# Packed small inputs, a first block in four pieces, and products of a cleared tile at the start

**Trace summary.** The page is one execution under the profiler, slowest core; times in us unless marked ns, Lnnn a source line. Parts: engine busy times, 40 slices in busy tenths (PEclk is TensorE's granted clock), DMA queues, the critical chain, the costliest instruction groups (busy, mean ns, idle before and its releaser), DMA issues.

```text
span 1769.3 us, 19425 instructions
## 1 busy us (share of the span) xinstructions
PE 1741.7 (98%) x7736; PEld 1399.1 (79%) x7736; DVE 1226.3 (69%) x1266; ACT 933.5 (53%) x1184; POOL 0.2 (0%) x4
## 2 busy tenths in 40 slices
PE   6999999999999999999999999999999999999998
PEld 2557778888888888888888888888888888888886
DVE  4999889875585545655475457554588666889986
ACT  0223445745555445654475446554565455667775
POOL 0000000000000000000000000000000000000000
PEclk9999999999999999999999999999999999999999
DMA  9756456545574546565565557364665567998994
GB/s 360 319 205 261 176 200 252 220 145 213 193 307 169 212 167 252 186 229 194 200 262 200 198 206 289 139 246 183 219 249 222 214 231 290 386 376 334 375 391 159
DMA packets 66954, 425.81 MB, mean 241 GB/s; under 512 B 7984, under 2 KB 13872, under 8 KB 15920
## 3 DMA queue, kind: packets, MB, share of 16 engines
q1 hardware_dynamic: 59616, 421.55, 62.8%
q10 hardware_dynamic: 7248, 3.02, 0.6%
HBM read 422.45 MB, written 2.10 MB: 240 GB/s over the span
## 4 chain that ended last, share of the span: by engine, by line
PE 96%; DMA 1%; ACTq 1%; DVE 0%; ACT 0%; issue 0%
PE ps_main L992 18%; PE ps_main L993 18%; PE ps_main L991 18%; PE ps_part L991 9%; PE ps_part L993 9%; PE ps_part L992 9%; PE ps_main L997 6%; PE ps_rows L1007 4%; DMA rb_b<-in_b 1%; ACTq L739 1%; PE ps_h L1001 1%; PE ps_h L1003 1%; PE ps_h L1002 1%; PE ps_h L991 0%; PE ps_h L1021 0%; PE ps_h L993 0%
## 5 line engine op out<-in xcount | busy, mean ns | idle before, releaser
L981 DVE TENSOR_TENSOR pool<-land,pool 128x2048 fp32r<-128x2048 f32 x362 | 823.0, 2287 | 316.8 <-ACT pool L667 274.5
L667 ACT CAST pool<-land 128x2048 fp32r<-128x2048 f32 x298 | 568.7, 1912 | 344.6 <-PE ps_part L993 182.9
L991 PE MATMUL ps_main<-pool,x_hi 128*128 128x512 f32 x1416 | 557.9, 394 | 0.0
L993 PE MATMUL ps_main<-pool,x_lo 128*128 128x512 f32 x1416 | 551.6, 390 | 0.0
L992 PE MATMUL ps_main<-pool,x_hi 128*128 128x512 f32 x1416 | 551.4, 389 | 0.0
L991 PEld LDWEIGHTS ps_main<-pool,x_hi 128*128 128x128 f32 x1416 | 266.0, 188 | 55.7 <-issue 1.4
L992 PEld LDWEIGHTS ps_main<-pool,x_hi 128*128 128x128 f32 x1416 | 266.0, 188 | 55.6 <-issue 1.7
L993 PEld LDWEIGHTS ps_main<-pool,x_lo 128*128 128x128 f32 x1416 | 265.8, 188 | 55.5
L991 PE MATMUL ps_part<-pool,x_hi 128*128 128x512 f32 x712 | 282.5, 397 | 0.7 <-DVE x_lo L923 0.7
L993 PE MATMUL ps_part<-pool,x_lo 128*128 128x512 f32 x712 | 277.4, 390 | 0.0
L992 PE MATMUL ps_part<-pool,x_hi 128*128 128x512 f32 x712 | 277.3, 389 | 0.0
(11 more groups left out here) (121 smaller groups left out, 869.7 us busy)
## 6 DMA issues: line engine op xcount, KB each, us to landing
land<-in_at SPq DMA_DIRECT2D x334, 1024.0 KB, 4.9
land<-in_a SPq DMA_DIRECT2D x64, 1024.0 KB, 7.1
x_res<-in_x SPq DMA_DIRECT2D x8, 256.0 KB, 13.6
out<-h ACTq DMA_DIRECT2D x8, 256.0 KB, 13.7
agg<-in_xt SPq DMA_DIRECT2D x4, 256.0 KB, 9.5
h<-in_xt SPq DMA_DIRECT2D x4, 256.0 KB, 6.9
w_uv_W<-in_uv_W ACTq DMA_DIRECT2D x3, 64.0 KB, 13.5
w_vu_W<-in_vu_W ACTq DMA_DIRECT2D x3, 64.0 KB, 16.8
```

Of the source, the lines that this page charges most:

```text
L667: nc.scalar.copy(pool[:, HI[v], :], loaded(v)).then_inc(act_groups, 1)
L981: nc.vector.tensor_tensor(pool[:, RAW[v], :], loaded(v), pool[:, HI[v], :].bitcast(F32), ALU.subtract).then_inc(lo_done, 1)
L991: nc.tensor.matmul(bank[:, :], tile(hi, jt), block_hi, start=t.first and j == 0, stop=False)
L993: return nc.tensor.matmul(bank[:, :], tile(lo, jt), block_hi, start=False, stop=t.final and j == GJ - 1)
```

**Starting point.**

| what | before |
|---|---|
| median of 3 runs | 1770.45 us (1769.38 to 1770.53) |
| the profiled execution, its own time | 1771.07 us |
| its span in the profile | 1769.3 us |
| TensorE matmul busy (PE) | 1741.7 us, 98% |
| TensorE weight loads (PEld) | 1399.1 us, 79% |
| VectorE (DVE) | 1226.3 us, 69% |
| ScalarE (ACT) | 933.5 us, 53% |
| DMA | 425.81 MB, mean 241 GB/s |

**Task.**

```python
x = _layernorm(x + relu((inv_deg * A_prime @ x) @ W.T + b))   # A_prime = a*adj + (1-a) on the diagonal
x = _layernorm(x + x @ W_self + (adj @ x / deg) @ W_neigh)
u, v = x, v_node_feats
for _ in range(3):
    v = _mlp(adj @ u, uv_W1, uv_b1, uv_W2, uv_b2, uv_W3, uv_b3)
    u = _mlp(adj @ v, vu_W1, vu_b1, vu_W2, vu_b2, vu_W3, vu_b3)
x = _layernorm(x + v)
x = _layernorm(x + (adj / deg) @ x @ W_in + (adj.T / deg_t) @ x @ W_out)
```

**Patch.** The small inputs are packed on the host into two arrays. `first` (128 x 257: `W_t`, the first bias, `alpha`) is loaded behind block 0, `later` (128 x 1542: all other tables) behind block 8, both from SyncE's queue. Block 0 is loaded in four pieces with a semaphore each. The loads of `xt` for the residual mix move: row 0's behind block 3 (it was block 2), each other row's from block 2 of its own row to block 6 of the row before. TensorE first makes 32 products of a cleared 128 x 128 tile. The wait for the constants leaves the first `deg` step; the first `turn` step waits for `later`, the first `rows` step for `first`.

```diff
+BLANKS = 32
...
                 blocks = a_blocks if vis.p == NPROD - 1 else at_blocks
-                sp.dma_start(land[:, RAW[v], :], blocks[vis.row, vis.g]).then_inc(raw_in[RAW[v]], 16)
-                if vis.p == 0 and v % NG == 2:
-                    row = vis.row
+                if v:
+                    sp.dma_start(land[:, RAW[v], :], blocks[vis.row, vis.g]).then_inc(raw_in[RAW[v]], 16)
+                else:
+                    for j in range(GJ):
+                        piece = slice(j * CH, (j + 1) * CH)
+                        sp.dma_start(land[:, RAW[v], piece], blocks[vis.row, vis.g][:, piece]).then_inc(first_in[j], 16)
+                    sp.dma_start(first_t[:, :], small_first).then_inc(small_first_in, 16)
+                if v == NG:
+                    sp.dma_start(later_t[:, :], small_later).then_inc(small_later_in, 16)
+                if v == 3 or vis.p == 0 and v % NG == 6 and vis.row < NCH - 1:
+                    row = 0 if v == 3 else vis.row + 1
                     if row >= 2:
                         sp.wait_ge(mix_ready, row - 1)
                     sp.dma_start(xt_in[row % 2][:, :], chunk(xt, row)).then_inc(xt_landed[row % 2], 16)
...
-            small = [(w[k], mats[k]) for k in mats] + [(ident, ident_d)]
-            small += [(col_bias[k], cols[k].rearrange("(p a) -> p a", a=1)) for k in cols]
-            small += [(row_bias[k], rows[k].rearrange("(a f) -> a f", a=1).to_broadcast([P, P])) for k in rows]
-            act.dma_start(alpha_t[:, :], alpha.rearrange("(a f) -> a f", a=1).to_broadcast([P, 1])).then_inc(alpha_in, 16)
-            for dst, src in small:
-                act.dma_start(dst[:, :], src).then_inc(consts_in, 16)
...
+            nc.vector.memset(tile(pre, 0), 0.0).then_inc(blank, 1)
             nc.vector.memset(eps_t[:, :], EPS)
             nc.vector.memset(ones[:, :], 1.0)
-            dve.wait_ge(alpha_in, 16)
+            dve.wait_ge(small_first_in, 16)
...
                 if step == "deg":
-                    if row == 0:
-                        pe.wait_ge(consts_in, n_const)
                     pe.wait_ge(folded, row + 1)
...
                 if step == "turn":
+                    if e == NCH:
+                        pe.wait_ge(small_later_in, 16)
...
                     if kind == DIFF:
+                        if row == 0:
+                            pe.wait_ge(small_first_in, 16)
...
+            pe.wait_ge(blank, 1)
+            for _ in range(BLANKS):
+                nc.tensor.matmul(tile(ps_h3, 0), tile(pre, 0), tile(pre, 0), start=True, stop=True)
             for what, *which in PLAN.order["PE"]:
...
                     if not vis.split:
-                        wait_landed(pe, t.v)
+                        if t.v:
+                            wait_landed(pe, t.v)
...
                 for j in range(2 * half, 2 * half + 2):
+                    if t.v == 0:
+                        pe.wait_ge(first_in[j], 16)
                     last = product(bank, t, j)
```

More of the change, by code:

```diff
@@ L441 @@
 RAW, HI = PLAN.raw_buf, PLAN.hi_buf
-LOADED = {v: sum(RAW[i] == RAW[v] for i in range(v + 1)) for v in RAW}
+LOADED = {v: sum(RAW[i] == RAW[v] for i in range(1, v + 1)) for v in RAW}
 SPLITS = {v: i for i, v in enumerate(PLAN.splits)}
@@ L467, in count, with tile_of, adj_resnorm @@
     return sum(KIND[p] in kinds for p, _ in CHUNKS[:e])
-def adj_resnorm(nc, x, xt, at_blocks, a_blocks, mats, rows, cols, alpha, ident_d, out):
+def tile_of(t, i):
+    return t[:, i * P:(i + 1) * P]
+def adj_resnorm(nc, x, xt, at_blocks, a_blocks, small_first, small_later, out):
     with ExitStack() as ctx:
@@ L520, in adj_resnorm @@
         ones = sb("ones", [P, 1])
-        alpha_t = sb("alpha_t", [P, 1])
         one_less = sb("one_less", [P, 1])
[L523 to L533, removed]
+        first_t, first_r = both("first_t", FIRST_WIDTH)
+        later_t, later_r = both("later_t", LATER_WIDTH)
+        bias_t, alpha_t = tile_of(first_t, 1), first_t[:, 2 * P:]
+        w = {"W_t": tile_of(first_t, 0)}
+        w |= {name: tile_of(later_t, i) for i, name in enumerate(LATER)}
+        w_lo = {name: tile_of(later_r, i) for i, name in enumerate(LAYERS)}
+        w_lo[KEPT] = sb("w_lo_" + KEPT, [P, P], F32R)[:, :]
+        w_hi = {name: sb("w_hi_" + name, [P, P], F32R) for name in LAYERS}
+        ident, bias3_t = w["ident"], w["b3"]
+        cols_at = P * len(LATER)
+        col_bias = {name: later_t[:, cols_at + i:cols_at + i + 1] for i, name in enumerate(COLS)}
         ps_main = [psum(f"ps_main{i}", [P, CH]) for i in range(BANKS)]
@@ L540, in adj_resnorm @@
         xt_landed = [sem(f"xt_landed{i}") for i in range(2)]
-        alpha_in = sem("alpha_in")
-        consts_in = sem("consts_in")
+        blank = sem("blank")
+        first_in = [sem(f"first_in{j}") for j in range(GJ)]
+        small_first_in = sem("small_first_in")
+        small_later_in = sem("small_later_in")
         raw_in = [sem(f"raw_in{i}") for i in range(BUFS)]
@@ L585, in adj_resnorm @@
         stored = [sem(f"stored{i}") for i in range(2)]
-        n_const = 16 * (len(mats) + len(cols) + len(rows) + 1)
         def source(p):
@@ L613, in wait_landed @@
         def wait_landed(eng, v):
-            eng.wait_ge(raw_in[RAW[v]], 16 * LOADED[v])
+            if v:
+                eng.wait_ge(raw_in[RAW[v]], 16 * LOADED[v])
+            else:
+                for j in range(GJ):
+                    eng.wait_ge(first_in[j], 16)
         def loaded(v):
@@ L696, in epilogue @@
                     new = ps_h2[:, :] if p == 2 else agg[:, :]
-                    bias = col_bias[tag(p) + "_b1"][:, :]
+                    bias = col_bias[tag(p) + "_b1"]
                     nc.scalar.activation(h1_hi[:, :], new, ACT.Prelu, bias=bias, alpha=SLOPE)
@@ L706, in epilogue @@
                             act.wait_ge(rows_done, e)
-                    bias = col_bias[tag(p) + "_b2"][:, :]
+                    bias = col_bias[tag(p) + "_b2"]
                     if KIND[p] in HIDDEN_KINDS:
@@ L714, in epilogue @@
                     nc.scalar.activation(h3[:, :], ps_h3[:, :], ACT.Prelu,
-                                         bias=col_bias[tag(p) + "_b3"][:, :], alpha=SLOPE).then_inc(h3_ready, 1)
+                                         bias=col_bias[tag(p) + "_b3"], alpha=SLOPE).then_inc(h3_ready, 1)
                 if step == "std":
@@ L807, in epilogue @@
                         dve.wait_ge(rows_done, e)
-                    nc.vector.scalar_tensor_tensor(h1[:, :], main_bank(p, row)[:, :], alpha_t[:, :], x_mix[:, :],
+                    nc.vector.scalar_tensor_tensor(h1[:, :], main_bank(p, row)[:, :], alpha_t, x_mix[:, :],
                                                    ALU.mult, ALU.add).then_inc(agg_done, 1)
@@ L842, in epilogue @@
                     nc.vector.tensor_copy(row_sum[:, QT * row:QT * row + QT], ps_h2[:, :QT])
-                    nc.vector.tensor_scalar(deg_mix[:, :], ps_h2[:, :QT], alpha_t[:, :], one_less[:, :],
+                    nc.vector.tensor_scalar(deg_mix[:, :], ps_h2[:, :QT], alpha_t, one_less[:, :],
                                             ALU.mult, ALU.add).then_inc(deg_step, 1)
@@ L863, in epilogue @@
                             last = nc.vector.scalar_tensor_tensor(tile(pre, q), tile(ps_rows, q), inv_diff[:, q:q + 1],
-                                                                  row_bias["b"][:, :], ALU.mult, ALU.add)
+                                                                  bias_t, ALU.mult, ALU.add)
                         last.then_inc(rows_read, 1)
@@ L877, in epilogue @@
                     elif kind == MLP_NORM:
-                        b3 = row_bias["b3"]
                         nc.vector.tensor_tensor(pre[:, :].rearrange("p (q f) -> p q f", q=QT),
                                                 ps_rows[:, :].rearrange("p (q f) -> p q f", q=QT),
-                                                b3[:, :].rearrange("p (a f) -> p a f", a=1).to_broadcast([P, QT, P]),
+                                                bias3_t.rearrange("p (a f) -> p a f", a=1).to_broadcast([P, QT, P]),
                                                 ALU.add).then_inc(rows_read, 1)
@@ L938, in split_weights @@
                 for name in LAYERS:
-                    last = nc.vector.tensor_copy(w_hi[name][:, :], w[name][:, :])
+                    last = nc.vector.tensor_copy(w_hi[name][:, :], w[name])
                 last.then_inc(weights_hi, 1)
@@ L942, in split_weights @@
                 for name in LAYERS:
-                    last = nc.vector.tensor_tensor(w_lo[name][:, :], w[name][:, :], w_hi[name][:, :].bitcast(F32), ALU.subtract)
+                    last = nc.vector.tensor_tensor(w_lo[name], w[name], w_hi[name][:, :].bitcast(F32), ALU.subtract)
                 last.then_inc(weights_split, 1)
@@ L959, in column_degrees @@
                 safe_inverse(2, 6)
+            nc.vector.memset(tile(pre, 0), 0.0).then_inc(blank, 1)
```

(32 more changed lines are left out.)

**Effect.** New time over old: 0.9965, so close to no change.

The changed kernel takes 1763.2 us (median of 6 runs, 1762.76 to 1764.82) against 1769.97 us for the kernel before, run beside it (1768.72 to 1770.77): 6.8 us less, a ratio of 0.9965 with a 95% interval of 0.9952 to 0.9977.

A forecast was written before the change was run, and what follows sets the result against it. TensorE, 98% busy, bounds the kernel, so only its holes at the start can be won: 11.4 us from the second hole and the half clock, less 1.5 to 2 us given back, leaves 9.5: 1761 us, range 1757 to 1766.

The forecast's parts named there:

- the half clock: TensorE's eight passes behind the idle time before row 0's degrees, 6.07 us: about 2.6 us of it was to vanish.
- the second hole: TensorE's 8.21 us idle before row 0's degrees: closing it starts row 1 near 39 us instead of 47.7.
- The blanks win nothing: At TensorE's start: 64 blank passes end near 10.3 us, then 64 warm passes of 0.43 end at 37.8, as before.
- 1.5 to 2 us are given back: VectorE's first sum of row 1 needs block 9, landing behind 0.8 MB of later tables, near 39.4 us; row products wait.
- The sum, 9.5 us: Whole kernel: 11.4 us won at the start, less 1.5 to 2 us given back, leaves 9.5 us: 1761 us.
- the landing of the blocks: Row 0's last block estimated by bytes, 11.1 MB at 410 GB/s from 4.7 us: 32 us, the fold at 36.5.
- The way to a slower end: Rows 1 and 2: TensorE runs out of VectorE's splits, two holes of some 6 us each, 1775 us; slower 0.02.

**Why the prediction was right, and where its sum was off.**

The main cause of the 6.8 us: TensorE's idle time of 8.21 us before the first row's degrees is gone, with the half clock behind it. It had two releasers, one right behind the other: the last of the small loads, which let it go at 46.00 us, and VectorE's fold, done at 44.63 us because ScalarE issued 21 small loads (not 22, as the description of the kernel before has it) ahead of the split of `x` that VectorE's sums stand behind. In the kernel before, moving the wait for the constants alone gave 1769.85 us, moving ScalarE's split ahead of 18 of the 21 loads alone 1769.13 us, and both together 1760.88 us, against 1770.2 to 1770.4 us for the kernel before beside them. No packing, pieces or blanks were in that last kernel, so nothing else of the change was needed for the gain. Nor did they cost much by themselves: with its tables loaded later the changed kernel took 1761.05 us, level with it.

Point by point, as the prediction put it:

- "What is won is the second hole": right. The degrees start at 38.63 instead of 46.00 us, and the two edits above won 9.3 us.
- The blanks win nothing, since the first product starts later but warm: right. With the blanks left out the kernel took 1763.08 us, against 1763.2 with them. Their end was mis-sized: 10.3 us was expected and the first product started at 11.16, with row 1 at 39.44 instead of 39 us. This cost nothing: without blanks the first row's degrees began 1.95 us earlier and the wait for `h` behind them, TensorE's input for row 0's products, took up the time.
- The half clock was worth 2.6 us: nearly. The eight passes fell from 6.07 to 3.68 us, 2.4, and the granted clock of 45 to 50 us rose from 0.50 to 1.00. The prediction read the 2.6 us off twice: from the passes (6.07 less 3.4) it is time lost, but from the mean clock of 0.87 in 50 to 60 us it is time spent at half clock, of which half is lost, so that reading bears nothing out.
- 1.5 to 2 us are given back, because the tables land ahead of block 9 and VectorE's first sum of row 1 waits for it: the mechanism is right, and it was a little dearer. The sum started at 40.47 us, not 39.4, and the row products waited 2.02 us. With the tables loaded behind block 16 instead of block 8 the kernel took 1761.05 us, 2.1 less.
- The sum, 9.5 us, was too high: by the traces 8.4 are won when row 1's passes go on behind row 0's products (54.53 to 46.10). The mis-sized term is the landing of the blocks, which was worked out by bytes. The last block of row 0 was expected at 32 us, and its sum began at 33.56; the fold was expected at 36.5, and ended at 37.83; block 9 was expected near 39.4, and its sum began at 40.47, 1.07 us late. Row 0's products began 4.67 us after that sum here, 4.67 without blanks, 4.66 with the tables behind block 16 and 4.66 in the kernel before with both edits, so this lateness alone makes the 1.1 us between 9.5 and 8.4.
- The medians hold less than the traces: 6.8 us, where the profiled spans differ by 8.0. The profiled execution of the kernel before, at 1771.07 us, lies 1.1 above its median, so the rows of that one trace promise about 1 us more than the medians do. The 0.4 us between 8.4 and 8.0 are not located.
- The way to a slower end, two holes on VectorE's splits, did not come about: TensorE is busy 10.00 of 10.00 us in each stretch from 50 to 80 us. It was nearer than it looks. The split of row 1's first high and low block ended at 65.89 us and TensorE's product of it began at 66.31, 0.4 us later; before the change there were 3.6 us between them (71.11 and 74.73).

Two notes on how a profile is read here. TensorE's busy time rose by 5.7 us (1741.7 to 1747.4) while the time fell, since the blanks count as work: without them it is 1739.6 us, at the same time of the kernel. The Trainium skill ("Trainium Kernel Development and Optimization", Performance Expectations) warns that matmul busy time is a bad metric for the distance to the limit and names the busy share of weight loads as one of two good ones. The first half agrees with this trace; the second does not hold for blanks, which raise the weight loads too: 80% with them (1406.2 us) and 79% without (1396.7 us), at 1763.2 and 1763.08 us.

All small loads moved from ScalarE's queue to SyncE's, and the rate of the DMA stayed: 403 to 420 GB/s before and 410 to 422 after in the five stretches of 5 us from 10 to 35 us, when these loads were moving. What changed is when ScalarE is free to work: its first split came at 24.65 us before and at 3.58 after. The Trainium skill ("DMA: Bandwidth & Descriptors", Issuing engines are not separate DMA queues) says that loads issued on several engines share the same 16 DMA engines and save only the time to issue them; the trace agrees, and here that issue time, 22.6 us on ScalarE (0.74 to 23.33), was one of the two causes of the hole.

**What to carry to other kernels.**

A wait has the releaser that came last, and behind it may stand another that came almost as late. Before removing a wait, look up when the next of its conditions is met: here it was 1.4 us earlier (44.63 and 46.00 us), so either repair alone was worth nothing that could be measured and both together 9.3 us.

An engine's first step stands behind the loads that its program issues ahead of it: here ScalarE issued from 0.74 to 23.33 us and its first split came at 24.65. Put the first step that another engine waits for ahead of those loads. And a load that is needed late should stand late in its queue: 0.8 MB ahead of a block that was waited for cost 2 us.

**What the runs showed of the hardware that was not expected.**

The beginning of a kernel on TensorE differs from one profiled execution to the next, where the program is the same. The 64 passes of row 0 from a start at 8.57 us took 29.22 us in the kernel before, and 30.29 from 8.60 us with only the wait for the constants moved, which changes nothing until the degrees. The 64 passes of the blanks took 10.28 us in the changed kernel and 8.90 with its later tables behind block 16. In the kernel before the weight loads take 0.34 us each up to 11.29 us and 0.19 from 11.88 us on; with ScalarE's split first and the waits moved they still take 0.34 at 13.81 us. 0.34 us is also what they take behind the hole of the kernel before (48.73 to 52.14 us), where the granted clock reads 0.50 up to 50 us. In the first microseconds it reads 1.00 throughout, so the slow beginning is seen in the lengths and distances of TensorE's own instructions, not in the granted clock:

```profile
11.29 0.34 PEld L997 LDWEIGHTS ps_main<-land,x_res 128*128 128x128 f32 x1 [0.52 <-issue]
11.88 0.19 PEld L997 LDWEIGHTS ps_main<-land,x_res 128*128 128x128 f32 x1 [0.24 <-issue]
```

A small load can take as long as a large one beside a full queue: the last bias load of the kernel before, 64 KB, was issued by 23.33 us and let TensorE go at 46.00 us, 22.7 us later. The blocks of 1 MB issued in the first 60 us took a median of 19.4 us from issue to landing; the core's loads moved 403 to 420 GB/s from 20 to 40 us and 314 from 40 to 45.
